# Moving one addition of a scan's mixture from VectorE to eight TensorE products, and the identity rows to ScalarE's bias

### What does this kernel compute?

```python
def _combine(left, right, W):
    B, T, C = left.shape                       # 4, 1024, 128; LANES = 4, hd = 32
    q = left.reshape(B, T, LANES, hd)
    k = right.reshape(B, T, LANES, hd)
    v = ((left + right) @ W).reshape(B, T, LANES, hd)
    scores = jnp.einsum('btld,btmd->btlm', q, k) * hd ** (-0.5)
    att = jax.nn.softmax(scores, axis=-1)
    z = jnp.einsum('btlm,btmd->btld', att, v)
    denom = (1.0 + jnp.arange(LANES, dtype=z.dtype))[None, None, :, None]
    z = _rms_norm(z) / denom
    return left + z.reshape(B, T, C)

def _pscan2(x, W, identity):
    d = 1
    while d < T:
        ident = jnp.broadcast_to(identity, (B, d, C))
        shifted = jnp.concatenate([ident, x[:, :-d]], axis=1)
        x = _combine(shifted, x, W)
        d *= 2
    return x
```

### What was edited?

The first lane's values no longer pass through VectorE. `w_first` holds the first lane's columns of the scan's matrix four times, once for each lane of the result, and eight products of `both_t` with it open the sum in `ps_h`; the three terms are added to that. The products into `ps_v` then have 96 columns each instead of 128. `both_t` gets two buffers, since it is now read twice. The identity rows are no longer added by TensorE: ScalarE adds them as a bias while it copies `ps_t` to `both_t`, in a separate instruction for the rows that need it.

```diff
+        w_first = sb("w_first", [P, P])
+        ident_col = sb("ident_col", [P, 1])
...
-        both_t = sb("both_t", [P, J * P])
+        both_t = sb("both_t", [P, 2, J * P])
...
             def both_out(n):
-                if n >= 1:
-                    act.wait_ge(v_full, v_use[order[n - 1]] + 1)
-                evacuate(both_t, order[n])
+                d = 1 << order[n][1]
+                rows = max(d // J, 1)
+                if n >= 2:
+                    act.wait_ge(first_added, n - 1)
+                if n == 0:
+                    act.wait_ge(ident_in, 32)
+                into = both_t[:, n % 2].rearrange("p (j t) -> p j t", j=J)
+                summed_t = ps_t[:].rearrange("p (j t) -> p j t", j=J)
+                for half in range(2):
+                    first, last = half * J // 2, (half + 1) * J // 2
+                    new = slice(first, max(first, min(d, last)))
+                    old = slice(new.stop, last)
+                    act.wait_ge(t_full, t_use[order[n]] + half + 1)
+                    if new.stop > first:
+                        out = nc.scalar.activation(into[:, new, 0:rows], summed_t[:, new, 0:rows], ACT.Identity,
+                                                   bias=ident_col[:])
+                        out = nc.scalar.activation(into[:, new, rows:], summed_t[:, new, rows:], ACT.Copy)
+                    if last > old.start:
+                        out = nc.scalar.activation(into[:, old], summed_t[:, old], ACT.Copy)
+                    out.then_inc(t_free, 1)
...
                     for j in slots:
                         into = ps_t[:, j * P:(j + 1) * P]
                         if d >= J:
                             last = nc.tensor.matmul(into, q_sb[:, b, j], eye_and[:, level - 3], start=j == slots[0],
-                                                    stop=False)
+                                                    stop=j == slots[-1])
...
-                    first_rows = max(d // J, 1)
-                    if new:
-                        at = ps_t[:].rearrange("p (j t) -> p j t", j=J)[:, new[0]:new[-1] + 1, 0:first_rows]
-                        last = nc.tensor.matmul(at, ident_row[0:1, :], ones[0:1, 0:1].to_broadcast([1, len(new) * first_rows]),
-                                                start=False, stop=True)
                     last.then_inc(t_full, 1)
 
-            def add_terms(n):
-
+            def add_first(n):
+
+                if n == 0:
+                    pe.wait_ge(w_first_ready, 1)
                 if n >= 1:
                     pe.wait_ge(own_scaled, n)
+                for j in range(J):
+                    half, at = divmod(j, J // 2)
+                    last = nc.tensor.matmul(ps_h[:, half, at * C:(at + 1) * C], both_t[:, n % 2, j * P:(j + 1) * P],
+                                            w_first[:], start=at == 0, stop=False)
+                last.then_inc(first_added, 1)
+
+            def add_terms(n):
+
                 for m in range(KEYS):
...
-                                                start=(m == 0), stop=(m == KEYS - 1))
+                                                start=False, stop=(m == KEYS - 1))
...
-            def products(src_t, rhs, key, width, t_key):
-
-                pe.wait_ge(v_free, v_use[key])
+            def differences_of_v(n):
+
+                pe.wait_ge(v_free, v_use[order[n]])
                 for j in range(J):
                     if j % (J // 2) == 0:
-                        pe.wait_ge(t_free, t_use[t_key] + j // (J // 2) + 1)
-                    last = nc.tensor.matmul(ps_v[:, j * width:(j + 1) * width], src_t[:, j * P:(j + 1) * P], rhs,
-                                            start=True, stop=True)
+                        pe.wait_ge(t_free, t_use[order[n]] + j // (J // 2) + 1)
+                    last = nc.tensor.matmul(ps_v[:, j * C:j * C + KEYS * HD], both_t[:, n % 2, j * P:(j + 1) * P],
+                                            w_scan[:, HD:], start=True, stop=True)
                 last.then_inc(v_full, 1)
...
             for n in range(STAGES):
-                products(both_t, w_scan[:], order[n], C, order[n])
+                differences_of_v(n)
...
                 if n + 1 < STAGES and not waits_for_neighbour(n + 1):
                     both_transposed(n + 1)
+                add_first(n)
                 add_terms(n)
...
                 for m in range(KEYS):
-                    last = tt(terms[:, :, :, m], att[:, s, :, :, m:m + 1].to_broadcast([P, J, LANES, HD]),
-                              v4[:, :, 1 + m:2 + m].to_broadcast([P, J, LANES, HD]), ALU.mult)
-                    if m < KEYS - 1:
-                        last.then_inc(terms_ready, 1)
-                after(step(last))
-                tt(terms[:, :, :, 2], terms[:, :, :, 2], v4[:, :, 0:1].to_broadcast([P, J, LANES, HD]),
-                   ALU.add).then_inc(v_free, 1)
+                    tt(terms[:, :, :, m], att[:, s, :, :, m:m + 1].to_broadcast([P, J, LANES, HD]),
+                       v4[:, :, m:m + 1].to_broadcast([P, J, LANES, HD]),
+                       ALU.mult).then_inc(terms_ready if m < KEYS - 1 else v_free, 1)
```

More of the change, by code:

```diff
@@ L253, in adaln_block @@
         next_done, next_copied, next_t_copied = sem("next_done"), sem("next_copied"), sem("next_t_copied")
-        norm_sum, norm_total, norm_ready, w_scan_ready = (
-            sem("norm_sum"), sem("norm_total"), sem("norm_ready"), sem("w_scan_ready"))
+        norm_sum, norm_total, norm_ready, w_scan_ready, w_first_ready = (
+            sem("norm_sum"), sem("norm_total"), sem("norm_ready"), sem("w_scan_ready"), sem("w_first_ready"))
         t_full, t_free, v_full, v_free = sem("t_full"), sem("t_free"), sem("v_full"), sem("v_free")
@@ L277, in adaln_block @@
             sem("keys_ready"), sem("pool_prod"), sem("summed"), sem("terms_ready"))
-        shifted_ready, expo_ready, z_full, zsq_ready = (
-            sem("shifted_ready"), sem("expo_ready"), sem("z_full"), sem("zsq_ready"))
+        shifted_ready, expo_ready, z_full, zsq_ready, first_added = (
+            sem("shifted_ready"), sem("expo_ready"), sem("z_full"), sem("zsq_ready"), sem("first_added"))
         arg_ready, guess_ready, root_ready, own_scaled, half_ready, state_ready = (
@@ L554, in weights @@
                              w1[bass.ds(e, 1)].rearrange("a c f -> c (a f)")).then_inc(w1_in[g % WEIGHT_BUFFERS], 16)
-            sp.wait_ge(ident_in, 16)
+            sp.wait_ge(ident_in, 32)
             def load(q):
@@ L866, in _ @@
                           .to_broadcast([P // 2, C])).then_inc(ident_in, 16)
+            act.dma_start(ident_col[:], identity.rearrange("(c a) -> c a", a=1),
+                          allow_slow_non_contiguous=True).then_inc(ident_in, 16)
             nc.scalar.preload_act_table_set("natural_log_exp_and_others")
@@ L1115, in both_transposed @@
                 pe.wait_ge(shifts_ready, 1 + SHIFTS)
-                pe.wait_ge(ident_in, 16)
                 for half in range(2):
                     slots = range(half * J // 2, (half + 1) * J // 2)
-                    new = [j for j in slots if j < d]
                     for j in slots:
@@ L1127, in both_transposed @@
                             last = nc.tensor.matmul(into, q_sb[:, b, (j - d) % J], eye[:] if j >= d else wrap[:],
-                                                    start=False, stop=j == slots[-1] and not new)
-                    first_rows = max(d // J, 1)
-                    if new:
-                        at = ps_t[:].rearrange("p (j t) -> p j t", j=J)[:, new[0]:new[-1] + 1, 0:first_rows]
-                        last = nc.tensor.matmul(at, ident_row[0:1, :], ones[0:1, 0:1].to_broadcast([1, len(new) * first_rows]),
-                                                start=False, stop=True)
+                                                    start=False, stop=j == slots[-1])
                     last.then_inc(t_full, 1)
-            def add_terms(n):
+            def add_first(n):
+                if n == 0:
+                    pe.wait_ge(w_first_ready, 1)
                 if n >= 1:
                     pe.wait_ge(own_scaled, n)
+                for j in range(J):
[4 more added lines that the diff above has]
+            def add_terms(n):
                 for m in range(KEYS):
@@ L1449, in _ @@
                ALU.subtract).then_inc(w_scan_ready, 1)
+            nc.vector.tensor_copy(w_first[:].rearrange("p (l d) -> p l d", d=HD),
+                                  w_scan[:, 0:HD].rearrange("p (l d) -> p l d", l=1)
+                                  .to_broadcast([P, LANES, HD])).then_inc(w_first_ready, 1)
             dve.wait_ge(emptied, 16 * PAIRS * 2)
```

### What did one profiled run look like?

The page is one execution under the profiler, slowest core; times in us unless marked ns, Lnnn a source line. Parts: engine busy times, 40 slices in busy tenths (PEclk is TensorE's granted clock), DMA queues, the critical chain, the costliest instruction groups (busy, mean ns, idle before and its releaser), DMA issues. The chain is left out here.

```text
span 847.1 us, 12216 instructions
## 1 busy us (share of the span) xinstructions
PE 692.7 (82%) x3930; PEld 519.9 (61%) x3930; DVE 607.6 (72%) x889; ACT 281.6 (33%) x746; POOL 656.3 (77%) x524
## 2 busy tenths in 40 slices
PE   6769998989888988888888777667768979999790
PEld 4558766646555655555555555434435979999790
DVE  5667699999999998998997589997887460000303
ACT  3332322222222322222225641112213556656360
POOL 6799589998888988988987584789880667777751
PEclk9889999999899998998998979799988989999896
DMA  9920010110110110110210000121114348787864
GB/s 275 184 68 26 26 51 25 50 50 26 50 51 26 50 50 26 50 50 26 50 38 14 26 26 27 38 72 48 49 40 117 99 142 225 203 236 229 270 189 158
DMA packets 56516, 73.15 MB, mean 86 GB/s; under 512 B 7156, under 2 KB 32804, under 8 KB 56456
## 3 DMA queue, kind: packets, MB, share of 16 engines
q1 hardware_dynamic: 50728, 62.76, 27.2%
q0 software_dynamic: 4544, 9.38, 3.1%
q10 hardware_dynamic: 1184, 0.24, 0.1%
HBM read 34.72 MB, written 16.66 MB: 61 GB/s over the span
## 5 line engine op out<-in xcount | busy, mean ns | idle before, releaser
L1146 PE MATMUL ps_h<-terms,eye 128*128 128x512 f32 x480 | 248.8, 674 | 71.8 <-DVE terms L1524 71.8
L693 POOL TENSOR_TENSOR prod<-left,keys 128x768 f32<-128x768 f32 x124 | 222.5, 1817 | 7.7 <-POOL keys L661 4.7
L1146 PEld LDWEIGHTS ps_h<-terms,eye 128*128 128x128 f32 x480 | 98.6, 216 | 195.3 <-issue 183.6
L959 ACT ACTIVATE z_sq<-ps_h 128x512 f32<-128x512 f32 x80 | 47.7, 597 | 279.1 <-PE ps_h L1146 279.1
L1524 DVE TENSOR_TENSOR terms<-att,ps_v 128x1024 f32<-128x1024 f32 x120 | 139.0, 1213 | 0.4
L702 POOL TENSOR_TENSOR q_sb<-left,z 128x512 f32<-128x512 f32 x60 | 74.8, 1270 | 50.0 <-DVE z L1500 50.0
L1457 DVE TENSOR_REDUCE score<-prod 128x48 f32<-128x1536 f32 x62 | 105.7, 1744 | 2.3 <-POOL prod L693 2.3
L1691 DVE TENSOR_TENSOR v_sb<-v_sb,q_sb 128x1024 f32<-128x1024 f32 x4 | 4.9, 1237 | 136.7 <-DMA q_sb<-back_y 136.7
L747 POOL DMA_INDIRECT back_y<-prod,back_row x78 | 77.7, 996 | 31.3 <-issue 18.9
L1157 PEld LDWEIGHTS ps_v<-w_scan,both_t 128*128 128x128 f32 x640 | 79.8, 198 | 33.0 <-issue 23.2
L1157 PE MATMUL ps_v<-w_scan,both_t 128*128 128x128 f32 x640 | 82.0, 283 | 18.1 <-ACT both_t L892 15.7
(11 more groups left out here) (231 smaller groups left out, 1010.5 us busy)
## 6 DMA issues: line engine op xcount, KB each, us to landing
w_now<-in_L_ffn_w_dram SPq DMA_DIRECT2D x78, 256.0 KB
left<-q_sb SPq DMA_DIRECT2D x36, 224.0 KB
prod<-sorted_h SPq DMA_DIRECT2D x18, 260.0 KB, 3.5
sorted_h<-terms SPq DMA_DIRECT2D x2, 1300.0 KB, 21.7
sorted_h<-terms SPq DMA_DIRECT2D x2, 1235.0 KB, 19.5
x_sb<-in_L_attn_x_dram SPq DMA_DIRECT2D x4, 512.0 KB, 6.5
v_sb<-back_y SPq DMA_DIRECT2D x4, 512.0 KB, 4.6
q_sb<-back_y SPq DMA_DIRECT2D x4, 512.0 KB, 5.9
```

Source lines behind the costliest of these rows:

```text
L693: tt(prod[:, n % 2, :, l], l4[:, :, l:l + 1, :].to_broadcast([P, J, KEYS, HD]), keys[:], ALU.mult).then_inc(pool_prod, 1)
L1146: last = nc.tensor.matmul(ps_h[:, half], eye[:], terms[:, half * J // 2:(half + 1) * J // 2, :, m], start=(m == 0), stop=(m == KEYS - 1))
```

### How fast was the old version?

| | before |
|---|---|
| median of 3 runs | 849.62 us (848.31 to 850.2) |
| profiled execution: own time, span | 849.19 us, 847.1 us |
| TensorE busy | 692.7 us (82%) |
| GpSimd busy | 656.3 us (77%) |
| VectorE busy | 607.6 us (72%) |
| ScalarE busy | 281.6 us (33%) |
| granted TensorE clock | 0.918 |
| sums of the terms on TensorE, L1146 | 480 instructions, 248.8 us, 71.8 us idle before |

### What was expected?

Early stages were taken as bound by a loop of scaling, GpSimd's products and VectorE's reduction, with 17 stages waiting for TensorE's half-clock mixture. 3 + 15 - 3 = 15 us less gave 834.6 us, range 820 to 848.

### Did it help?

The edit saved 1.1% of the run time.

The median is 840.32 us (839.63 to 841.1) against 849.69 us for the kernel before; the ratio is 0.9892, 95% interval 0.9875 to 0.991. The time lies 5.7 us above the forecast 834.6 us.

What follows compares the result with a forecast made beforehand.

Steps and rivals of the forecast that it cites:

- 3 us lost in the opening stages: Twelve opening stages, where TensorE transposes twice with little idle time: it gets 1.95 us, less the identity products; about 3 us lost.
- The relief of VectorE is hidden behind GpSimd: Early stages: dropping VectorE's 1.22 us addition shortens the loop by only 0.15 us; about 3 us over roughly 22 stages.
- The step on the mechanism: Early stages: VectorE's second reduction needs GpSimd's last product, so the loop through GpSimd is lengthened only 0.15 us by the addition.
- 15 us from the clock: Mixture on TensorE: new products fill idle time, clock mostly stays up; some 15 of 22.5 us of VectorE's waits come back.
- the strongest way to a slower kernel: Clock still falls, eight products start at half speed, 3.9 us; 0.75 us in 17 stages brings 862 us; slower: chance 0.10.

### Why was the prediction right in its direction and too large?

The prediction gave three terms: about 3 us from VectorE's relief (the addition of 1.22 us that it no longer does) in the early stages, 15 us from TensorE's clock, and 3 us lost in the opening stages; 849.6 us would become 834.6 us. It became 840.32 us (ratio 0.9892, 0.9875 to 0.991). In what follows the scan's forty stages are counted from 0, and each is measured from the scaling on VectorE that ends the stage before to its own.

**Main cause.** TensorE's clock mostly no longer falls ahead of the sum of the terms: the eight products fill its idle time there, and in the early stages past the opening the sum no longer starts at half clock. In the two profiles the gain lies in stages 8 to 27 (257.12 to 247.62 us) and in the last six stages (98.10 to 93.14 us). With VectorE's 1.22 us put back into the changed kernel (the third term formed twice) these parts took 249.05 and 94.13 us. So 12.0 of the 14.5 us came without any relief of VectorE, 8.1 of the 9.5 us in stages 8 to 27, where the relief adds 1.4 us. Instructions of the sum took 674 ns each before, 595 ns in the old kernel with only eight products added, 594 ns after the change, and 671 ns with only the addition taken away. The old kernel with only eight products added, whose results are overwritten, already reached the ratio 0.9942 (0.9916 to 0.9968). In the last six stages the three other kernels with eight products and an untouched GpSimd took 93.4 to 94.1 us, the kernel with the addition alone taken away 102.7 us.

In a stage of the kernel before where TensorE had idled 2.66 us before the sum, the sum's first 3.2 us ran at half clock, and 0.76 of the clock was granted over the stage; in the answering stage after the change it was 1.00. The page "TensorE: Matmul & The Clock Gate" of the Trainium skill states, in "What's actually happening", that the array's clock is gated according to how busy it has recently been, and that activity lifts the throttle. The traces agree: 0.76 and 1.00.

Over the whole kernel the clock's share is smaller, since the products also cost. In the changed kernel with VectorE's work put back, 2.9 us more went up to stage 2 and 4.0 us more in stages 28 to 33, and the ratio was 0.9958 (0.9937 to 0.9979): some 3.6 us gained of the change's 9.2.

**The relief of VectorE is hidden behind GpSimd: right, and smaller still.** The prediction said that 1.22 us less on VectorE gives 0.15 us a stage, as the second reduction waits for GpSimd's last product. It gave 0.08 us (12.46 to 12.38), and 1.8 us in stages 3 to 27 instead of the 3 us. VectorE's wait for GpSimd before these reductions rose from 2.3 to 32.8 us. With one of GpSimd's four products of a stage halved, 0.8 us less, the changed kernel's stage fell to 11.86 us, while the kernel before stayed at 12.46 us (one run each). The step on the mechanism held.

**15 us from the clock: the term that was mis-sized.** The prediction counted on 15 of the 22.5 us that VectorE had waited for the squares. These waits fell to 10.6 us, by 11.9 us, and not all of that reached the time. In stages 8 to 27 they went altogether (7.0 us before), and it is there that 8.1 us were gained without the relief. In stages 28 to 39 they went only in part, and GpSimd took over: VectorE's waits for GpSimd ahead of the late reductions rose from 5.2 to 16.9 us, and these twelve stages took 205.83 us instead of 208.64, only 2.8 us less. So the term was some 8 to 11 us. In stage 31 the eight products themselves ran at half clock, 3.69 us, as did the small products with the experts' gate ahead of them (3.48 us, before 1.85); the squares came 4.19 us late, and the stage took 20.42 us instead of 17.71. That is what the prediction named as the strongest way to a slower kernel, at 0.75 us in each of 17 stages; it happened in stage 31, at 2.7 us. The kernel with the products alone and the two with a part of the change undone took 20.2 to 20.9 us there too, the one with only the addition taken away 17.71 us. In stages 36 to 38 GpSimd's scores ended the wait, and each stage gained 0.4 us.

**3 us lost in the opening stages: the amount was near, the place was wrong.** The prediction charged twelve opening stages with two transpositions; in the program nine of these open the scan and three come later. From stage 3 on they lose nothing (12.38 us against 12.46), since the identity products left TensorE: with them back there a stage takes 12.80 us. It is close: with GpSimd shortened these stages took 12.29 us, in which TensorE showed no idle time. The loss is at the start instead, 3.9 us up to stage 2: in stage 0 the eight products come between the transposition and the terms, and the sum of the terms began at 83.52 instead of 81.69 us; stages 1 and 2 then took 1.0 us longer each.

**What stays open.** Over the whole kernel the relief counts for more than in stages 3 to 27: with VectorE's work put back the ratio was 0.9958 against 0.9892, some 5.6 us, of which the traces place 1.8 us there. Stages 28 to 39 took 205.8 and 206.3 us in the two kernels with products and relief and an untouched GpSimd, 208.7 and 209.4 us in the two with products and no relief. That is one profiled execution each, and three kernels without the products, one with GpSimd shortened, differed there by more (208.6 to 213.6 us), so how much of it is the relief's own is not settled. Nor do the whole times add up from the parts: the addition taken away alone gave 0.9942 (0.9915 to 0.9968), the products added alone the same, both together with the identity rows still on TensorE 0.9945 (0.9923 to 0.9966), the products and the move of the identity rows without the relief 0.9958. No two of the three parts gained more than one, and all three gave 0.9892; the traces explain this only in part.

### What carries over to other kernels?

Where an engine's clock falls in short waits, work moved into those waits can cost less than nothing: eight products whose results were overwritten made the old kernel some 0.6% faster (0.9942, 0.9916 to 0.9968). Look at what the engine did ahead of the slow stretch, and at whether the moved work is ready in time to fill it. Where work is taken off a busy engine, look for the second wait a few rows on: 1.22 us of VectorE became 0.08 us a stage, as another engine's loop was only that much shorter. Work moved onto an engine costs time in stages where it does not idle, here 1.8 us in stage 0 and 1.0 us in each of the next two, so count these apart.

### What did the runs show of the hardware that had not been expected?

A VectorE multiplication with both operands in SBUF took 2.00 us beside GpSimd's products, where the same size with one operand in PSUM took 1.22 us, and GpSimd's two products went from 3.57 to 4.55 us. The page "SBUF — State Buffer" of the Trainium skill, in "Who interferes with whom", says that a VectorE instruction with two SBUF inputs contends with a GpSimd instruction that reads SBUF, and that the port pair they share is an exclusive lock. The trace agrees, with 0.78 us more for the one and 0.98 us for the other.

Eight products of 96 columns took 1.92 us, of 128 columns 1.95 us: a quarter fewer columns saved almost nothing at this size.
